# Graph convolution with 20 dense tiles and 12 gathered groups each, in place of 25 tiles and 8

### Which function is being tuned?

```python
def _hconv(x, src, dst, ew, w1, b1, w2, b2, g, b):
    h = relu(x @ w1 + b1)
    msg = ew[:, None] * h[src]
    agg = segment_sum(msg, dst, num_segments=x.shape[0])
    h = agg @ w2 + b2
    return relu(_bn(h, g, b))
...
# mixer: k, v normed per head of 64
dots = einsum('bhnd,bhne->bhde', k, v)
```

### What was edited?

The first 2560 destinations are dense, in 20 tiles, and 240 groups are gathered, 12 to a tile. The build's `make`, one-hot and `apply` pieces are spread over 12 places. In the reload stage three mixer tiles go to a dense tile in 16 looped turns, one to the 17th turn and none to the last three; these four are unrolled. The start stage looks up 11 runs of edge pairs in place of 13. The second convolution's `w2` is loaded at its batch norm stage, in place of at the start.

```diff
-G, T = 8, 25
+G, T = 12, 20
...
-RUNS = -(-PAIRS // P)
+RUNS = -(-(PAIRS + PT) // P)
...
+MIXES = G // SLOTS
+MIXED_TURNS = NT // MIXES // 2 * 2
...
-BUILD_AT = {0: (0, 1), 1: (2, 3, 4), 2: (5, 6, 7)}
-APPLY_AT = {3: (0, 10), 4: (10, 20), 5: (20, 30), 6: (30, 40), 7: (40, 49)}
-HOT_AT = {0: (4, 5), 1: (6, 7), 4: (8,), 5: (9,), 6: (10,), 7: (11,)}
-DUP_AT = 3
+BUILD_AT = {0: (0, 1), 1: (2, 3), 2: (4, 5), 3: (6, 7)}
+HOT_AT = {0: (4, 5), 1: (6,), 2: (7,), 6: (8,), 7: (9,), 8: (10,), 9: (11,)}
+DUP_AT = 4
+APPLY_AT = {j: ((j - 4) * NT // (G - 4), (j - 3) * NT // (G - 4)) for j in range(4, G)}
+RELOAD_AT = {j: (j * NT // (G - 1), (j + 1) * NT // (G - 1)) for j in range(G - 1)}
+
+def mix_turns(eng, body, looped=MIXED_TURNS):
+    with eng.Fori(0, looped // 2) as i:
+        for s in range(2):
+            body(i * 2 + s, s)
+    for t in range(looped, T):
+        body(t, t % 2)
+
+def mixes(t, h):
+    return not isinstance(t, int) or t * MIXES + h < NT
...
                 def body(t, s):
                     for j in range(G):
                         group(t * G + j, j)
-                        h = j // (G // 2)
-                        mixing = not isinstance(t, int) or 2 * t + h < NT
-                        if mixing and j % (G // 2) == 0:
-                            keys_values(t * 2 + h, h)
-                        if j < G - 1:
-                            apply(t, s, j * (NT // (G - 1)), (j + 1) * (NT // (G - 1)))
-                        if mixing and j % (G // 2) == G // 2 - 1:
-                            dots(2 * t + h, h)
+                        h = j // SLOTS
+                        if mixes(t, h) and j % SLOTS == 0:
+                            keys_values(t * MIXES + h, (s * MIXES + h) % 2)
+                        if j in RELOAD_AT:
+                            apply(t, s, *RELOAD_AT[j])
+                        if mixes(t, h) and j % SLOTS == SLOTS - 1:
+                            dots(t * MIXES + h, (s * MIXES + h) % 2)
                     turn(t)
-                tiles(pe, body, count=T)
+                mix_turns(pe, body)
...
+                sp.dma_start(w2[:, :, :], d.cw2[1].rearrange("(c p) n -> p c n", p=P)).then_inc(w2_loaded, 16)
...
+            if mixing:
+                pe.wait_ge(w2_loaded, 16)
             chunks(pe, body)
```

More of the change, by code:

```diff
@@ L39 @@
 KEYS = 2 * NT
-RUNS = -(-PAIRS // P)
+RUNS = -(-(PAIRS + PT) // P)
 RUN = P + 1
 FIRSTS = 1024
-assert FAST * GC <= NCH and SLOTS == 4 and G % SLOTS == 0 and NT % (G - 1) == 0
+assert FAST * GC <= NCH and SLOTS == 4 and G % SLOTS == 0
+MIXES = G // SLOTS
+MIXED_TURNS = NT // MIXES // 2 * 2
 AHEAD = 4
@@ L46 @@
 TILE_FIELDS = PT * FIELDS
-assert BATCHES == G and BATCHES % AHEAD == 0 and PAIRS + PT == RUNS * P
-BUILD_AT = {0: (0, 1), 1: (2, 3, 4), 2: (5, 6, 7)}
-APPLY_AT = {3: (0, 10), 4: (10, 20), 5: (20, 30), 6: (30, 40), 7: (40, 49)}
-HOT_AT = {0: (4, 5), 1: (6, 7), 4: (8,), 5: (9,), 6: (10,), 7: (11,)}
-DUP_AT = 3
+assert (T + 2) * PT <= RUNS * P
+assert BATCHES <= G and BATCHES % AHEAD == 0
+BUILD_AT = {0: (0, 1), 1: (2, 3), 2: (4, 5), 3: (6, 7)}
[11 more added lines that the diff above has]
+    return not isinstance(t, int) or t * MIXES + h < NT
 HEADS, DH = 8, 64
@@ L169, in start_stage @@
         found = sb("found", [P, RUNS, P], I32)
-        compared = sb("compared", [P, RUNS * P])
+        compared = sb("compared", [P, max(RUNS * P, 4 * NGP + 1)])
         run = sb("run", [P, RUNS, RUN, 3], I32)
@@ L249, in _ @@
             dve.wait_ge(rows_found, 16 * RUNS)
-            lower = compared[:, :].rearrange("p (k e) -> p k e", e=P)
+            lower = compared[:, 0:RUNS * P].rearrange("p (k e) -> p k e", e=P)
             step(nc.vector.tensor_tensor(lower, found[:, :, :], by_pair(two_p[:, :]), ALU.is_lt))
@@ L364, in _ @@
             sp.wait_ge(fields_out, RUNS)
-            sp.dma_start(d.fields[:, 0:(T + 1) * TILE_FIELDS], by_tile).then_inc(fields_stored, 16)
-            sp.dma_start(d.fields[:, (T + 1) * TILE_FIELDS:], by_tile[:, 0:TILE_FIELDS]).then_inc(fields_stored, 16)
-            sp.wait_ge(fields_stored, 32)
+            sp.dma_start(d.fields[:, :], by_tile).then_inc(fields_stored, 16)
+            sp.wait_ge(fields_stored, 16)
             sp.wait_ge(spans_moved, 112)
@@ L627, in turn @@
                 def turn(t, s):
[L628 to L636, removed]
+                    for h in range(MIXES):
+                        if not isinstance(t, int) or t * MIXES + h + 2 < NT:
+                            sp.wait_ge(k.kv_ready, t * MIXES + (h + 1))
+                            load_x(t * MIXES + (h + 2), (s * MIXES + h) % 2)
+                    if not isinstance(t, int) or t + 2 < T:
+                        sp.wait_ge(out_ready, t + 1)
+                        load_adj(t + 2, s)
+                mix_turns(sp, turn, MIXED_TURNS - 2)
             def slow(g):
@@ L710, in body @@
                 def body(t, s):
[L711 to L714, removed]
+                    for h in range(MIXES):
+                        if mixes(t, h):
+                            square(t * MIXES + h, (s * MIXES + h) % 2)
+                            root(t * MIXES + h, (s * MIXES + h) % 2)
                     copy_out(t)
-                tiles(act, body, count=T)
+                mix_turns(act, body)
         @block.tensor
@@ L772, in dots @@
                 pe.wait_ge(k.scaled, t + 1)
-                ends = is_last(t)
+                ends = isinstance(t, int) and t == NT - 1
                 for b in range(INNER // P):
@@ L946, in body @@
                     for j in range(G):
-                        h = j // (G // 2)
-                        mixing = not isinstance(t, int) or 2 * t + h < NT
+                        h = j // SLOTS
                         select(t * G + (j + 1), (j + 1) % SLOTS)
                         add(t * G + j, j)
[L951 to L954, removed]
+                        if mixes(t, h) and j % SLOTS == 0:
+                            variance(t * MIXES + h, (s * MIXES + h) % 2)
+                        if mixes(t, h) and j % SLOTS == 1:
+                            scale(t * MIXES + h, (s * MIXES + h) % 2)
                     add_dense(t)
-                tiles(dve, body, count=T)
+                mix_turns(dve, body)
             def slow(g):
@@ L1084, in batch_norm_stage @@
             w_q, w_out = sb("w_q", [P, INNER // P, C]), sb("w_out", [P, INNER // P, C])
-            mix_loaded, xT_loaded = sem("mix_loaded"), sem("xT_loaded")
+            w2_here = sb("w2_here", [P, CB, C])
+            mix_loaded, xT_loaded, w2_loaded = sem("mix_loaded"), sem("xT_loaded"), sem("w2_loaded")
             mid_psum = ps("mid_psum", [P, 2, NODE_CHUNK])
@@ L1092, in batch_norm_stage @@
         block = ctx.enter_context(nc.Block())
-        w2, b2 = m.w2[layer], m.b2[layer]
+        w2, b2 = m.w2[layer] or w2_here, m.b2[layer]
         if not mixing:
@@ L1905, in build @@
                 m.bad, m.general = csb("bad_col", [P, 1]), csb("general", [1, 1], I32)
-                w2_last = csb("w2_last", [P, CB, C])
                 vecs = csb("vecs", [P, 2, 5, CB])
@@ L1912, in build @@
                     fsb, _, _ = make_tools(nc, first)
-                    m.w2 = [fsb("w2_first", [P, CB, C]), w2_last]
+                    m.w2 = [fsb("w2_first", [P, CB, C]), None]
                     m.weight_loads = loads + []
+                    m.weight_loads.append((m.w2[0][:, :, :], d.cw2[0].rearrange("(c p) n -> p c n", p=P)))
                     for i in range(2):
-                        m.weight_loads.append((m.w2[i][:, :, :], d.cw2[i].rearrange("(c p) n -> p c n", p=P)))
                         for n, v in enumerate(d.cvecs[i]):
@@ L1991 @@
     d.adj = nc.dram_tensor("adj", (T, P, PT * KEYS), F32, kind="Internal").ap()
-    d.fields = nc.dram_tensor("fields", (P, (T + 2) * TILE_FIELDS), BF16, kind="Internal").ap()
+    d.fields = nc.dram_tensor("fields", (P, RUNS * P * FIELDS), BF16, kind="Internal").ap()
     d.spans = nc.dram_tensor("spans", (4, NGP), I32, kind="Internal").ap()
```

### What does the profiler show before the change?

The page is one execution under the profiler, slowest core; times in us unless marked ns, Lnnn a source line. Parts: engine busy times, 40 slices in busy tenths (PEclk is TensorE's granted clock), DMA queues, the critical chain, the costliest instruction groups (busy, mean ns, idle before and its releaser), DMA issues. The chain is left out here.

```text
span 3890.5 us, 74083 instructions
## 1 busy us (share of the span) xinstructions
PE 3307.5 (85%) x23783; PEld 3084.3 (79%) x23784; DVE 2102.3 (54%) x5713; ACT 803.6 (21%) x1453; POOL 2047.5 (53%) x1905
## 2 busy tenths in 40 slices
PE   0769999999999986799999999999568389999990
PEld 0569999999999964699999999999257289999990
DVE  5876666666666645433333333333456466656664
ACT  0211111111111116111111111110454233333331
POOL 1157777777777740566666666665015321111145
PEclk9879999999999988899999999999767599999995
DMA  4445455444444443544445554443234312111136
GB/s 121 159 134 163 159 162 161 158 156 156 156 157 156 156 156 126 208 165 165 166 161 172 186 170 165 164 164 116 83 125 156 133 60 80 59 62 59 40 109 200
DMA packets 238398, 545.37 MB, mean 140 GB/s; under 512 B 46185, under 2 KB 136712, under 8 KB 234672
## 3 DMA queue, kind: packets, MB, share of 16 engines
q0 software_dynamic: 92416, 254.60, 22.0%
q1 hardware_dynamic: 141869, 285.90, 20.4%
q10 hardware_dynamic: 4072, 4.40, 0.4%
HBM read 386.95 MB, written 157.78 MB: 140 GB/s over the span
## 5 line engine op out<-in xcount | busy, mean ns | idle before, releaser
L658 POOL DMA_INDIRECT sb_build_rows<-h,sb_build_idx x800 | 938.5, 1173 | 264.0 <-issue 238.4
L658 POOL DMA_INDIRECT sb_reload_rows<-h,sb_reload_idx x800 | 769.7, 962 | 499.2 <-DVE sb_reload_idx L844 273.3
L752 PE MATMUL ps_reload_out<-sb_h,sb_reload_adj 128*128 128x256 f32 x2450 | 588.4, 392 | 0.0
L752 PE MATMUL ps_build_out<-sb_h,sb_build_adj 128*128 128x256 f32 x2450 | 572.4, 390 | 0.0
L752 PEld LDWEIGHTS ps_reload_out<-sb_h,sb_reload_adj 128*128 128x128 f32 x2450 | 557.5, 304 | 18.3 <-issue 11.7
L752 PEld LDWEIGHTS ps_build_out<-sb_h,sb_build_adj 128*128 128x128 f32 x2450 | 548.1, 304 | 0.0
L727 PEld LDWEIGHTS ps_build_part<-sb_build_sel,sb_build_rows 128*128 128x128 f32 x3200 | 383.1, 193 | 57.6 <-issue 52.1
L727 PE MATMUL ps_build_part<-sb_build_sel,sb_build_rows 128*128 128x64 f32 x3200 | 386.4, 274 | 48.9 <-DMA sb_build_rows<-h,sb_build_idx 32.7
L727 PEld LDWEIGHTS ps_reload_part<-sb_reload_sel,sb_reload_rows 128*128 128x128 f32 x3200 | 387.3, 193 | 6.4 <-issue 2.6
L727 PE MATMUL ps_reload_part<-sb_reload_sel,sb_reload_rows 128*128 128x64 f32 x3200 | 380.7, 272 | 1.0 <-DMA sb_reload_rows<-h,sb_reload_idx 1.0
L859 DVE TENSOR_TENSOR sb_agg<-ps_reload_part,sb_agg 128x128 f32 x200 | 58.4, 292 | 478.1 <-PE ps_reload_part L727 468.9
(11 more groups left out here) (317 smaller groups left out, 5093.3 us busy)
## 6 DMA issues: line engine op xcount, KB each, us to landing
adj<-sb_build_adj SPq DMA_DIRECT2D x200, 392.0 KB
sb_reload_adj<-adj SPq DMA_DIRECT2D x25, 3136.0 KB, 11.4
sb_raw<-W POOLq DMA_DIRECT2D x14, 1024.0 KB, 6.5
sb_ex_x<-routed SPq DMA_DIRECT2D x54, 256.0 KB, 2.7
expert_out<-sb_ex_y SPq DMA_DIRECT2D x52, 256.0 KB, 2.2
sb_build_rows<-h,sb_build_idx POOLq DMA_INDIRECT x800
sb_reload_rows<-h,sb_reload_idx POOLq DMA_INDIRECT x800, 2.8
h<-sb_h SPq DMA_DIRECT2D x98, 128.0 KB, 1.7
```

Of the source, the lines that this page charges most:

```text
L658: pool.indirect_dma_start(rows[:, s, c, :], None, d.h[:, :], bass.IndirectOffsetOnAxis(ap=idx[:, s, c:c + 1], axis=0)).then_inc(gathered[s ...
L752: last = nc.tensor.matmul(out, blocks(s)[:, :, i], m.h[:, i, :], start=i == 0, stop=i == NT - 1)
```

### How long did it take before?

| | before |
|---|---|
| median of 3 runs | 3895.34 us (3889.13 to 3898.45) |
| profiled execution | 3892.08 us, span 3890.5 us |
| PE busy | 3307.5 us (85%) |
| DVE busy | 2102.3 us (54%) |
| POOL busy | 2047.5 us (53%) |
| ACT busy | 803.6 us (21%) |
| granted TensorE clock, mean | 0.93 |
| moved by DMA | 545.37 MB, 140 GB/s |

### What was predicted before the run?

GpSimd was taken to bound the build already and the reload after the change, where TensorE had set the pace. 3895 + 162 (build) + 59 (reload) - 10 (start) = 4106 us; predicted 4105 us, range 4065 to 4175.

### What happened to the run time?

Run time went up by 5.9%.

| | before | after |
|---|---|---|
| median | 3895.14 us (4 runs) | 4125.53 us (4 runs, 4116.54 to 4131.55) |
| ratio | | 1.0588 (95% interval 1.0572 to 1.0604) |
| profiled span | 3890.5 us | 4123.5 us |
| PE busy | 3307.5 us | 3335.7 us |
| POOL busy | 2047.5 us | 2310.6 us |

The change makes the kernel 5.9% slower. These are the instruction groups of the kernel after in the two stretches of 900 us, 300 to 1200 us (build) and 1900 to 2800 us (reload); columns as in rows 1 and 2. The first four lines answer to the earlier trace rows, the last three to the earlier trace rows.

What follows compares the result with a forecast made beforehand.

Steps and rivals of the forecast that it cites:

- GpSimd bounds the build before the change: Build stage: GpSimd's 607 issues take 714.3 us and gaps 185.7 us, filling all 900 us; 4.0 us waits for an index.
- Build, +162 us: Build stage: a new tile costs GpSimd 67.4 us, 1348 us for 20, against 1186 us before.
- Had the stretch gone by issues: Build stage, alternative case: the stretch goes with issues instead of dense tiles, so 960 x 1.483 = 1424 us.
- The stretch comes from VectorE's one-hot work: Build stage: issues average 1177 ns against 961 in reload; VectorE's one-hot work adds 6.9 us per dense tile.
- Reload, +59 us: Reload stage: GpSimd needs 960 x 1.242 = 1192 us and becomes the bound, against 1133 us at TensorE's pace.
- The start, -10 us: Start stage: eleven runs in place of thirteen, less the later load of w2, estimated at -10 us.
- The way to the other side, near 3770 us with TensorE alone counting: Both gather stages: GpSimd's issues shorten when asked, TensorE alone counts, kernel near 3770 us; faster by over 0.2%: 0.04.

### Why was the prediction right?

The main cause of the slowdown is the number of indirect DMAs that GpSimd issues in each gather stage: 960 in place of 800, on an engine with next to no room in the build and some 110 us of room in the reload (800 issues at 1.266 us are 1013 us, and the stage took 1122.9). The kernel before with 150 more issues a stage, and nothing else of the change, took 4105.5 us against 3895.1; the change with 160 more takes 4125.5. With the changed split but three gathers a group in place of four, 720 issues a stage, the kernel took 3826.6 us.

- **GpSimd bounds the build before the change: right.** The prediction read this from busy time and gaps that fill 900 us of 900, which they do in any stretch, and from the 4.0 us of waits for an index. The reason that holds is the size of the gaps: 0.31 us in the mean of 607, where 0.30 us is the least that lies between two issues. TensorE was nearly full too (864 us of 900), so it took a run to tell the two apart: with half of TensorE's dense products left out, some 275 us of its work, the build only fell from 1181.4 to 1150.2 us, and TensorE waited for gathers 161.2 us in place of 32.7.
- **Build, +162 us: right.** Measured from first to last gather, +161.5 us (1181.4 to 1342.9). It rested on splitting an issue's cost into a part that goes by issues (0.96 us, as in the reload, and a gap of 0.30) and a part that goes by dense tiles: in the build the issues are longer, and this stretch was put at 6.9 us for each tile. Had the stretch gone by issues, the build would have taken 1424 us. In the changed kernel a tile has 48 issues of 1.096 us in the mean, so the stretch is 48 x (1.096 - 0.961) = 6.5 us a tile.
- **The stretch comes from VectorE's one-hot work: right, but it is not a fixed sum for each tile.** With one of the three bf16 multiplies of that work in place of all three, the mean issue fell from 1096 to 1040 ns and the build by 53 us. In the timelines of the builds of the kernel before and of the kernel after, every issue of more than 1.02 us (355 and 326 of them) overlaps that work. But with 150 more issues on the old split the stretch was 5.3 us a tile (132 us over 25), against 6.8 in the kernel before: it depends on how the issues meet that work (482 of 800 overlapped it and took 1.32 us in the mean before, 528 of 950 and 1.22 us there). So the agreement within 1 us in the build is luck in part; measured to the gathers that close the stage, the build grew by 155.9 us. The page "SBUF — State Buffer" of the Trainium skill, section "Who interferes with whom", says that a VectorE instruction with two SBUF inputs contends with a GpSimd instruction that reads SBUF. The multiplies have two SBUF inputs and a gather reads its indices from SBUF, and the 53 us agree. A bf16 copy with one input stretched issues too (1.25 us at 712.36 us in the kernel after), which that sentence does not cover; no run here shows which port it is.
- **Reload, +59 us: right in kind, too low.** The stage's bound went over from TensorE to GpSimd, as forecast: none of GpSimd's gaps is longer than 0.3 us from 1900 to 2800 us, and TensorE waits for gathers there, 39.8 us, where it waited for nothing before. But the stage took 91.5 us more (1122.9 to 1214.4). The step that failed is the size of this term. An issue was put at 1.242 us, by adding only the gaps named "issue" (179.0 us) and dividing by all 637 issues; the 72 gaps named after the index were left out whole, though every issue has at least 0.30 us behind the one before, whatever ends the gap. In the changed kernel, without the first wait (144.9 us), all gaps come to 261.3 + 31.5 = 292.8 us for 959, 0.305 each, and 960 x (0.961 + 0.305) = 1215 us, which is what was measured: 23 us more. The other 10 us are on the side of before, where 25 whole tiles at 45.3 us (1133 us) were set against 1122.9 us from first to last gather.
- **The start, -10 us: right.** The first gather starts 9.8 us earlier; what the fewer lookups and the later load of `w2` each gave was not measured. Another 10 us came back between the stages and after them (178.6 to 173.3, 1183.5 to 1178.6), which was not forecast. It is at least in part the way of measuring: before the change GpSimd sat idle 18.4 and 21.1 us ahead of the gathers that close a stage, after it 13.2 and 10.9 us, as it would if the gathers ran further ahead of TensorE before.
- **The way to the other side, near 3770 us with TensorE alone counting: it did not happen, and its price was too low.** It held that GpSimd's issues only fill the time that TensorE leaves them, so it needed issues that shorten when asked. They shorten little: 1173 to 1135 ns with TensorE's dense products halved. And with GpSimd relieved (three gathers a group in place of four) the new split takes 3826.6 us, so that 69 us rather than 125 were to be had. In its build TensorE waited for selections of VectorE 16 times in 900 us (31.6 us), and behind one of these waits, of 1.97 us, the granted clock was 0.58 for 7 us. How much of the missing 56 us this makes was not measured.
- **The bytes gathered do not set the cost.** With half of them (126 MB less) the kernel took 4129.7 us, and an issue of the build 1094 ns against 1096. That the profile's end of such an instruction is the end of writing descriptors and not of moving data is stated in the Trainium skill, "Perfetto Trace Analysis", section "DMA Instruction — SWDGE (GPSIMD)"; the half gathers agree with it.

The sum was 4106 us against 4125.5 measured, 20 us short. By the profiled spans, the reload was put 32 us too low (59 against 91.5), and the stretches between and after gave back 10.

### What carries over to other kernels?

When work is moved from one engine to another, price it on the engine that receives it, gaps included: here a group of 512 edges looked like 1.9 us on TensorE, but cost GpSimd 4 x 1.27 = 5.1 us, and the dense tile that it helped to replace cost GpSimd nothing but a stretch. An engine that shows 79% busy can be full: divide its idle time by its gaps, and look at the longest. In the build of the kernel before, 185.7 us over 607 issues is 0.31 us, against 0.30 us as the least that was seen between any two issues, so nothing was left to close. In the reload busy time and gaps made up the stretch just as well (611.9 + 288.8 us), but 109.8 us were waits of up to 3.6 us, and there the engine had room. A gap's name says what came last before it, not that it would go away.

### What was not expected of the hardware?

- An indirect DMA of 128 rows costs GpSimd the same time with 512 bytes a row as with 1024: 956 and 961 ns in the reload, with a gap of at least 0.30 us behind each.
- VectorE's bf16 one-hot work stretches the issues that it overlaps up to 2.0 us (the median of all is 0.96), by far less than its own time; beside its f32 selections alone no issue took more than 1.02 us. In the build of the kernel after it is about 129 us in all (1051.7 - 960 x 0.961) beside 160 batches of about 2.75 us, 440 us.
- TensorE's granted clock fell where it waited often for gathers. These lines give 300 to 1200 us (length, busy time and instructions of PE, PEld, DVE, ACT and POOL, granted clock, DMA share, GB/s), first of the kernel before:

```profile
300.00:1200.00 900.00, 864.10 (x7981) 853.29 (x7981) 602.62 (x1711) 134.18 (x171) 714.31 (x607) 1.00 0.50 158
```

and of the kernel after:

```profile
300.00:1200.00 900.00, 779.62 (x6504) 751.13 (x6504) 491.10 (x1532) 95.19 (x121) 704.12 (x644) 0.93 0.46 144
```

The clock was 0.93 against 1.00. That should have cost little there, since GpSimd's gaps left it no room to go faster; no run tests it.
